# Message loops of a graph network turned by one pair across bodies, with a second engine making half of the one-hots

## The chip, the core and the metric

The kernel runs on one core of a Trainium2 chip. The metric is the device time of one execution in microseconds (us). Five engines work from queues of their own and meet through semaphores: TensorE (PE in the rows; PEld is its weight load), VectorE (DVE), ScalarE (ACT), GpSimd (POOL), which here issues the indirect gathers, and SyncE (SP), which issues the plain DMAs. A letter q behind an engine's name means its sequencer, the part that handles branches, register arithmetic, waits and register loads.

## What is computed

Four graph layers over 3125 nodes with 128 features and 50000 edges, each followed by a residual sum and a layer norm. The second one matters here. It runs two rounds of message passing:

```python
for w1, b1, w2, b2 in [(m0w1, m0b1, m0w2, m0b2), (m1w1, m1b1, m1w2, m1b2)]:
    h_src, h_dst = (node_emb[src], node_emb[dst])
    m_fwd = _mlp(jnp.concatenate([h_src, edge_emb, h_dst], axis=-1), w1, b1, w2, b2)
    m_bwd = _mlp(jnp.concatenate([h_dst, edge_emb, h_src], axis=-1), w1, b1, w2, b2)
    new_emb = node_emb + segment_sum(m_fwd, dst) + segment_sum(m_bwd, src)
    node_emb = _mlp(new_emb, aw1, ab1, aw2, ab2)
```

The first matrix product of the message MLP is taken at the nodes, so an edge only adds three rows (its source's, its destination's and its own) and takes the relu of the sum. The second product is taken after the segment sums.

## The kernel before

The edges are sorted by destination and cut into NCH = 432 chunks of 128 edges; all edges of a chunk have their destinations in one block of 128 nodes. Two chunks make a pair, PAIRS = 8 pairs (BODY = 16 chunks) make a body, and a message round has ITERS = 27 bodies. There are two rounds, so 54 bodies and 432 pairs in all. Every engine has its own loop over the 27 bodies (`message(L)` on each), with the eight pairs written out inside.

For pair n of body i:

- POOL gathers the source rows: two indirect DMAs of 128 rows of 1 KB (L758), into one of eight slots of `gat_sb`. It waits for `idx_ready` (the row numbers of half a body, copied into the ring `gring` by DVE) and for `summed` of the pair that used the slot one body earlier.
- DVE makes the two one-hots of the pair, `hot` (L1380): 128x128, one where the column is the destination's place in the block. This is done two pairs ahead, as `hot(i, n + 2)`.
- PE turns the one-hots, `turned(n + 1)` (L1910, two transposes), ACT copies them out of PSUM as bf16, `turned_out` (L1000), and PE multiplies them with three bf16 pieces of the destination block's table, `local_part(n)` (L1918, six matmuls). Which block it is comes from registers, filled from `blkrow` by a register load.
- DVE adds the edge's own rows to the gathered ones, `half_total` (L1391), then adds PE's result, `total` (L1404, semaphore `summed`). ACT takes the relu, `relu` (L1008).
- PE multiplies the first half of the result with the one-hots, `sums` (L1928, four passes), and DVE adds the product to the block's row of the accumulator, `add` (L1310, two instructions, the block again from registers).
- SP loads the edges' own rows for half a body (L633) and stores the second half of the messages for half a body (L639).

The order is written by hand. In body i, for n = 0 to 7, DVE runs: `hot(n + 2)`, `total(n)`, `half_total(n + 1)` (not for n = 7), `add(n - 1)` (not for n = 0); behind n = 4 it copies the row numbers of the next body's first half (L1305), at the end it runs `add(7)` and copies those of the second half. `half_total(i, 0)` stands at the body's start, behind a `tag` copy (L1398). PE runs `turned(n + 1)`, `local_part(n)`, `sums(n - 1)`, and `sums(7)` at the end. ACT runs `turned_out(n + 1)`, `relu(n - 1)`, and `relu(7)` at the end. DVE and PE each load the 16 block numbers of a body into 16 registers at its start (`block_numbers`, L1313 and L1846, one register load each). So all engines finish a body's pairs before they go over to the next body; only the gathers, the row numbers, the first transposed one-hots and `hot` reach across.

Of the kernel before, what the change touches and what calls it, by code (L numbers as in the profile page):

```python
# [16 lines left out]
P = 128  # L17
# [54 lines left out]
ARENA = 39100  # L72
# [28 lines left out]
def gnn_kernel(nc, src, dst, etype, x, ea, wpack, rows, out):  # L101
    ctx = ExitStack()
    with ctx:
# [182 lines left out]
        rows_in = table[:, 0:WIDE * D].rearrange("p (c f) -> p c f", f=D)  # L286
        c6 = take(2 * TYPES).rearrange("p (k t) -> p k t", k=2)
# [150 lines left out]

        class Message:

            def __init__(self, m, stored):
# [5 lines left out]
                self.onehot = sem(f"m{m}_onehot")  # L447
                self.turned = sem(f"m{m}_turned")
# [390 lines left out]
        def _(act):  # L839
# [146 lines left out]
            for L in layers:  # L986
# [16 lines left out]
                def relu(i, n):  # L1003
# [4 lines left out]
                    act.activation(hid[:, n, :, 0:2 * D], pre[:, n % 2, :, :], ACT.Relu).then_inc(L.relu, 1)  # L1008

                turned_out(0, 0)  # L1010
                with act.Fori(0, ITERS) as i:
# [55 lines left out]
        def _(dve):  # L1067
# [309 lines left out]
            def message(L):  # L1377
                def hot(i, n):
                    for k in range(2):
                        last = dve.tensor_scalar(onehot[:, n % 4, k, :], iota128[:, :],  # L1380
                                                 dloc[:, bass.ds(i * BODY + (2 * n + k), 1)], None, ALU.is_equal)
                    last.then_inc(L.onehot, 1)
# [25 lines left out]
                def add(i, n, blks):  # L1408
                    dve.wait_ge(L.mm, START + i * PAIRS + (n + 1))
                    for k in range(2):  # L1410
                        add_chunk(L.added, i * BODY + (2 * n + k), blks[2 * n + k], D,
                                  sum_ps[n % 2][:, k * D:(k + 1) * D])
# [6 lines left out]
                with dve.Fori(0, ITERS) as i:  # L1419
                    blks = block_numbers(i)  # L1420
                    tag(i, 0)
                    half_total(i, 0)
                    for n in range(PAIRS):
# [11 lines left out]
                    list_half(gring, srcidx, 1, i * BODY + (BODY + HALF), L.idx_ready)  # L1435
                dve.wait_ge(L.added, START + NCH)
# [191 lines left out]
        def _(pe):  # L1628
# [274 lines left out]

            def message(L):
# [219 lines left out]
```

## Time and profile before

| | us |
|---|---|
| median of 3 runs | 4851.66 (4847.74 to 4851.94) |
| the profiled execution, its own time | 4862.66 |
| its span | 4860.8 |
| first message round, first to last `total` | 1916 to 2552 |
| second message round | 2796 to 3434 |

The profiled execution is 11.0 us (0.23%) above the median, and 1.9 us of it lie outside its span. The two message rounds cover some 1275 us, a quarter of the span; the rest is sorting, the other gather passes and the node stages, in which the same lines run before and after. How to read a row: an instruction's line number is that of the kernel file, times are us from the span's start, and a bracket tells how long the engine sat idle before the instruction and what ended that.

### The profile page before, as it was taken

What the parts mean: (1) busy time and instruction counts of PE and PEld (TensorE: products, weight loads), DVE (VectorE), ACT (ScalarE), POOL (GpSimd) and SP (SyncE); (2) the same over time, 40 slices, a digit from 0 to 9 for tenths busy, and PEclk for the clock granted to TensorE, in tenths of its full rate; (3) what the DMA queues carried; (4) which work ended last, traced back from release to release, by engine and by line L of the source; (5) the groups of instructions that cost most, each with busy time, mean ns of one, the idle gap of its engine ahead of it and who ended that gap; (6) DMA issues with size and microseconds to landing.
All of it is one profiled execution on the core that took longest, in us unless ns stands there. A gap on an engine that the chain in (4) does not pass through costs nothing.

```text
span 4860.8 us, 90365 instructions
## 1 busy us (share of the span) xinstructions
PE 3621.3 (75%) x20284; PEld 2876.1 (59%) x20285; DVE 2552.3 (53%) x8257; ACT 1385.7 (29%) x3324; POOL 2742.3 (56%) x2814
## 2 busy tenths in 40 slices
PE   6986665888883786777767677776789888885777
PEld 4765554777763774555546545554666666664775
DVE  6333335656511376777764577777442444446355
ACT  2321120000011404333327533333563333333411
POOL 0157777777766702777757377676541655562720
PEclk9999895555556998888879988888896555555997
DMA  9234333222324983777786477778652111113983
GB/s 291 70 104 132 130 125 81 52 53 53 50 9 146 386 237 93 183 182 187 183 141 194 125 179 181 183 185 164 167 137 90 43 40 40 40 43 44 400 270 93
DMA packets 666453, 669.50 MB, mean 138 GB/s; under 512 B 117649, under 2 KB 542970, under 8 KB 666249
## 3 DMA queue, kind: packets, MB, share of 16 engines
q0 software_dynamic: 134688, 357.94, 27.8%
q1 hardware_dynamic: 531690, 310.62, 24.0%
q8 instruction: 39, 0.64, 0.1%
q14 instruction: 36, 0.29, 0.0%
HBM read 434.62 MB, written 233.72 MB: 137 GB/s over the span
## 4 chain that ended last, share of the span: by engine, by line
PE 30%; issue 19%; POOL 18%; DVE 14%; DMA 11%; DVEq 5%; ACT 3%; POOLq 0%; ACTq 0%; SPq 0%
POOL records L752 7%; POOL arena L758 5%; PE psum L1865 4%; PE psum L2005 4%; DMA arena<-table_uw,gather_index_ring 4%; PE psum L1881 3%; DVE arena L1310 3%; PE psum L1862 3%; POOL arena L824 2%; DMA arena<-backward_messages,run_of_lane 2%; DMA source_rows<-arena,run_written_by_lane 2%; DVEq L1313 2%; POOL source_rows L817 2%; PE psum L1874 2%; POOL arena L807 1%
## 5 line engine op out<-in xcount | busy, mean ns | idle before, releaser
L758 POOL DMA_INDIRECT arena<-table_uw,gather_index_ring x864 | 873.1, 1011 | 630.7 <-DVE gather_index_ring L1305 330.3
L1310 DVE TENSOR_TENSOR arena<-arena,psum 128x128 f32 (+1 forms) x1980 | 568.5, 287 | 474.5 <-PE psum L1865 163.6
L758 POOL DMA_INDIRECT arena<-table_y,gather_index_ring x432 | 408.4, 945 | 410.9 <-PE psum L1899 188.9
L758 POOL DMA_INDIRECT arena<-x_in_rows,gather_index_ring x432 | 426.2, 987 | 140.7 <-issue 115.5
L752 POOL DMA_INDIRECT records<-arena,sort_index_ring x392 | 381.9, 974 | 196.9 <-issue 118.6
L1928 PE MATMUL psum<-arena 128*128 128x128 f32 x1728 | 339.7, 324 | 192.4 <-ACT arena L1008 183.9
L1918 PE MATMUL psum<-arena 128*128 x2592 | 460.8, 320 | 0.0
L1928 PEld LDWEIGHTS psum<-arena 128*128 128x128 f32 x1728 | 252.1, 210 | 286.7 <-DVE arena L1310 244.7
L1000 ACT ACTIVATE arena<-psum 128x256 bf16<-128x256 f32 x434 | 166.4, 383 | 815.1 <-PE psum L1910 807.9
L1910 PE MATMUL psum<-ident,arena 128*128 128x128 f32 x868 | 220.6, 343 | 217.8 <-issue 109.0
L1918 PEld LDWEIGHTS psum<-arena 128*128 128x128 bf16 x2592 | 289.0, 111 | 108.7 <-issue 0.2
L1989 PE MATMUL psum<-arena 128*128 x2016 | 264.1, 295 | 117.0 <-DVE arena L1541 83.2
L817 POOL DMA_INDIRECT source_rows<-arena,run_written_by_lane x252 | 255.0, 1012 | 165.4 <-ACT arena L978 99.6
L1953 PE MATMUL psum<-arena 128*128 128x128 f32 x2016 | 280.7, 291 | 76.4 <-ACT arena L867 54.0
L1865 PE MATMUL psum<-arena 128*128 128x128 f32 x864 | 333.5, 490 | 0.0
L1989 PEld LDWEIGHTS psum<-arena 128*128 128x128 f32 x2016 | 253.9, 209 | 127.5 <-issue 127.2
L807 POOL DMA_INDIRECT arena<-backward_messages,run_of_lane x252 | 248.0, 984 | 143.2 <-issue 65.0
L1391 DVE TENSOR_TENSOR arena<-arena 128x512 f32<-128x512 f32 x432 | 297.4, 689 | 56.5 <-DMA arena<-table_uw,gather_index_ring 46.6
L1541 DVE TENSOR_SCALAR arena<-arena,lane_number 128x512 f32<-128x512 f32 x252 | 127.8, 507 | 361.5 <-DMA arena<-src_local_by_group 310.6
L1666 PE MATMUL psum<-arena 128*128 128x256 f32 x784 | 213.6, 419 | 137.1 <-DVE arena L1206 98.8
L1953 PEld LDWEIGHTS psum<-arena 128*128 128x128 f32 x2016 | 249.5, 196 | 107.6 <-ACT arena L867 79.8
L1404 DVE TENSOR_TENSOR arena<-arena,psum 128x512 f32<-128x512 f32 x432 | 294.7, 682 | 29.0 <-PE psum L1918 27.7
(296 smaller groups left out, 6941.6 us busy)
## 6 DMA issues: line engine op xcount, KB each, us to landing
arena<-src_local_by_group SPq DMA_DIRECT2D x252, 256.0 KB
backward_messages<-arena SPq DMA_DIRECT2D x108, 516.0 KB
arena<-source_rows SPq DMA_DIRECT2D x108, 512.0 KB
arena<-records SPq DMA_DIRECT2D x108, 512.0 KB, 4.3
source_rows<-arena SPq DMA_DIRECT2D x1, 27648.0 KB
arena<-table_uw,gather_index_ring POOLq DMA_INDIRECT x864
arena<-ea_in_rows SPq DMA_DIRECT2D x98, 128.0 KB
table_y<-arena SPq DMA_DIRECT2D x25, 384.0 KB
```

Of the source, the lines that this page charges most:

```text
L752: pool.indirect_dma_start(out=rec_dram, out_offset=bass.IndirectOffsetOnAxis(ap=srow[:, e:e + 1], axis=0), in_=staging[:, e, :], in_offset ...
L758: pool.indirect_dma_start(out=gat_sb[:, n, k, 0:wide], out_offset=None, in_=rows, in_offset=bass.IndirectOffsetOnAxis(ap=gring[:, 2 * n + ...
L807: pool.indirect_dma_start(out=hb_in[:, g % BACK_GROUPS, :], out_offset=None, in_=hb_runs, in_offset=bass.IndirectOffsetOnAxis(ap=run_idx[: ...
L817: pool.indirect_dma_start(out=xs_dram, out_offset=bass.IndirectOffsetOnAxis(ap=run_to[:, g:g + 1], axis=0), in_=src_rows_sb[:, n, :], in_o ...
L1310: dve.tensor_tensor(slot, slot, ps, ALU.add).then_inc(p_added, 1)
L1391: dve.tensor_tensor(pre[:, n % 2, :, :].rearrange("p k (d f) -> p k d f", d=2), gat_sb[:, n, :, :].rearrange("p k (d f) -> p k d f", d=2), ...
L1404: dve.tensor_tensor(pre[:, n % 2, :, :], pre[:, n % 2, :, :], pre_ps[n % 4][:, :].rearrange("p (k f) -> p k f", k=2), ALU.add).then_inc(L. ...
L1865: last = pe.matmul(sum_ps[n % 2][:, k * 256:k * 256 + D], onehot[:, n % 4, k, :], gat_sb[:, n, k, 0:D], start=True, stop=True)
L1918: last = pe.matmul(pre_ps[n % 4][:, k * 2 * D:(k + 1) * 2 * D], ot_bf[:, n % 4, k * P:(k + 1) * P], piece[:, bass.ds(blks[2 * n + k], 1), ...
L1928: last = pe.matmul(sum_ps[n % 2][:, k * D:(k + 1) * D], onehot[:, n % 4, k, :], hid[:, n, k, 0:D], start=True, stop=True)
L1953: last = pe.matmul(banks[g][:, 0:D], back_hot[:, (2 * g + e // 2) % 7, e % 2, :], hb_rows[:, g, e, 0:D], start=e == 0, stop=e == RUN - 1)
L1989: last = pe.matmul(banks[g][:, e * D:(e + 1) * D], src_hot[:, g, e * P:(e + 1) * P], p.nodes[:, bass.ds(blks[g], 1), :].rearrange("p a f - ...
```

## The change

The three `message` loops are turned by one pair, so that a body's last pair is finished inside the next body.

- DVE: `half_total(i + 1, 0)` moves from the start of body i + 1 into the place behind `total(i, 7)`; `add(i, 7)` moves into pair 0 of the next body. The row numbers of the second half are then copied behind `add(i, 6)`. The first and last bodies are written out, and the loop runs over the 25 between them.
- PE: `sums(i, 7)` moves into pair 0 of the next body. Block numbers are loaded two at a time: PE has one load of two registers ahead of each pair's `local_part` (issued behind the `local_part` before it), DVE has one in each `add`. That is eight loads of two registers for each body and engine in place of one of sixteen.
- One-hots: DVE makes the first of a pair, ACT the second, from two activations: Square of (place - column) into `dst_sq`, then Relu of (1 - that). ACT's part of a pair runs `turned_out(n + 1)`, `relu(n - 1)`, `square(n + 2)`, `hot(n + 2)`. PE's `turned` waits for both engines. ACT's wait for `mm` at the start of a pair asks for one pair more than before.
- The arena grows by 260 columns, 256 of them for `dst_sq`.

The core of the diff:

```diff
 # ACT
+                def square(i, n):
+                    act.activation(dst_sq[:, n % 2, :], iota128[:, :], ACT.Square, scale=-1.0,
+                                   bias=dloc[:, bass.ds(i * BODY + (2 * n + 1), 1)]).then_inc(L.squares, 1)
+                def hot(n, count):
+                    act.wait_ge(L.squares, count + (L.hot0 + 1))
+                    act.activation(onehot[:, n % 4, 1, :], dst_sq[:, n % 2, :], ACT.Relu, scale=-1.0,
+                                   bias=ones[:, 0:1]).then_inc(L.onehot_act, 1)
+                def body(i, first):
                     for n in range(PAIRS):
-                        act.wait_ge(L.mm, START + i * PAIRS + (n - 2))
+                        act.wait_ge(L.mm, START + i * PAIRS + (n - 1))
                         turned_out(n + 1, i * PAIRS + (n + 1))
-                        if n:
+                        if n or not first:
                             relu(i, n - 1)
-                    relu(i, PAIRS - 1)
+                        square(i, n + 2)
+                        hot(n + 2, i * PAIRS + (n + 2))
 # DVE
                 def hot(i, n):
-                    for k in range(2):
-                        last = dve.tensor_scalar(onehot[:, n % 4, k, :], iota128[:, :],
-                                                 dloc[:, bass.ds(i * BODY + (2 * n + k), 1)], None, ALU.is_equal)
-                    last.then_inc(L.onehot, 1)
+                    dve.tensor_scalar(onehot[:, n % 4, 0, :], iota128[:, :],
+                                      dloc[:, bass.ds(i * BODY + 2 * n, 1)], None, ALU.is_equal).then_inc(L.onehot, 1)
-                def add(i, n, blks):
+                def add(i, n):
+                    blks = nc.values_load_multi_w_load_instructions(
+                        blkrow[0:1, bass.ds(i * BODY + 2 * n, 2)], engines=DVE_ENGINE, min_val=0, max_val=NB - 1,
+                        skip_runtime_bounds_check_because="a chunk's block is a count of at most NB - 1 blocks")[1]
                     dve.wait_ge(L.mm, START + i * PAIRS + (n + 1))
+                def body(i, first=False, last=False):
                     tag(i, 0)
-                    half_total(i, 0)
+                    if first:
+                        half_total(i, 0)
...
                         if n < PAIRS - 1:
                             half_total(i, n + 1)
-                        if n:
-                            add(i, n - 1, blks)
+                        elif not last:
+                            half_total(i + 1, 0)
+                        if n or not first:
+                            add(i, n - 1)
                         if n == 4:
                             list_half(gring, srcidx, 0, i * BODY + BODY, L.idx_ready)
-                    add(i, PAIRS - 1, blks)
                     list_half(gring, srcidx, 1, i * BODY + (BODY + HALF), L.idx_ready)
 # PE
                 def turned(n, count):
                     pe.wait_ge(L.onehot, count + 1)
+                    pe.wait_ge(L.onehot_act, count + (L.hot0 + 1))
...
+                def body(i, first):
+                    blks = pair_blocks(i, 0)
                     for n in range(PAIRS):
                         turned(n + 1, i * PAIRS + (n + 1))
                         local_part(i, n, blks)
-                        if n:
-                            sums(i, n - 1, blks)
-                    sums(i, PAIRS - 1, blks)
+                        if n < PAIRS - 1:
+                            blks = pair_blocks(i, n + 1)
+                        if n or not first:
+                            sums(i, n - 1)
```

## Rows read from the trace of the kernel before

**Rows 1.** Stretches of the span: busy by engine (instructions), PE clock, DMA share, GB/s
```profile
2213.10:2218.10 5.00, 4.79 (x21) 3.40 (x22) 3.70 (x10) 1.28 (x3) 3.78 (x5) 0.50 0.89 162
2195.00:2211.00 16.00, 12.16 (x79) 8.34 (x77) 13.63 (x42) 6.05 (x13) 11.51 (x11) 1.00 0.70 182
2136.30:2250.30 114.00, 82.39 (x482) 57.94 (x480) 87.39 (x262) 36.62 (x80) 82.22 (x80) 0.85 0.77 185
```

**Rows 2.** GpSimd in order of time: first gathers of two bodies, five bodies apart
```profile
2136.31 1.43 POOL L758 DMA_INDIRECT arena<-table_uw,gather_index_ring  x1 [1.54 <-DVE arena L1404]
...
2250.36 1.43 POOL L758 DMA_INDIRECT arena<-table_uw,gather_index_ring  x1 [1.91 <-DVE arena L1404]
```

**Rows 3.** Groups of instructions, 1950 to 2480 us: busy, mean, idle before, releasers
```profile
L758 POOL DMA_INDIRECT arena<-table_uw,gather_index_ring x370 | 376.4, 1017 | 154.8 <-issue 100.2 <-DVE arena L1404 51.8 <-DVE gather_index_ring L1305 2.7
```

**Rows 4.** All engines in order of time: a pair, then a turn between bodies
```profile
2203.32 0.16 DVE L1305 COPY gather_index_ring<-src_rows 128x8 int32 x1
2203.39 0.48 DVE L1380 TENSOR_SCALAR arena<-iota,dst_local 128x128 f32<-128x128 f32 x2
2203.78 0.68 DVE L1404 TENSOR_TENSOR arena<-arena,psum 128x512 f32<-128x512 f32 x1
2203.92 0.44 PE L1910 MATMUL psum<-ident,arena 128*128 128x128 f32 x2
...
2204.24 0.93 PE L1918 MATMUL psum<-arena 128*128 x6
...
2204.40 0.38 ACT L1000 ACTIVATE arena<-psum 128x256 bf16<-128x256 f32 x1 [1.34 <-PE psum L1910]
2204.45 1.43 POOL L758 DMA_INDIRECT arena<-table_uw,gather_index_ring  x1 [1.62 <-DVE arena L1404]
2204.68 0.62 ACT L1008 ACTIVATE arena<-arena 128x512 f32<-128x512 f32 x1
...
2206.00 0.68 DVE L1404 TENSOR_TENSOR arena<-arena,psum 128x512 f32<-128x512 f32 x1
...
2208.58 0.68 DVE L1404 TENSOR_TENSOR arena<-arena,psum 128x512 f32<-128x512 f32 x1
...
2213.18 0.69 PE L1910 MATMUL psum<-ident,arena 128*128 128x128 f32 x2 [2.42 <-issue]
...
2215.26 0.69 DVE L1404 TENSOR_TENSOR arena<-arena,psum 128x512 f32<-128x512 f32 x1
```

**Rows 5.** The same view, GpSimd alone: the twelfth gather of the next body
```profile
2218.92 0.95 POOL L758 DMA_INDIRECT arena<-table_uw,gather_index_ring  x1 [0.30 <-issue]
```

**Rows 6.** Register loads and their durations: min/median/max, by line and stretch
```profile
L1846 PEldq TENSOR_LOAD <-block_of_chunk x23: 2174/2292/2676, 1959.6 to 2461.8; - x23
L1313 DVEq TENSOR_LOAD <-block_of_chunk x23: 1242/1517/1651, 1961.1 to 2463.8; - x23
L1846 PEldq TENSOR_LOAD <-block_of_chunk x25: 1102/1106/1111, 3799.0 to 4411.5; - x25
L1996 PEldq TENSOR_LOAD <-block_of_chunk x108: 587/592/612, 1706.0 to 4787.8; - x108
L560 SPq TENSOR_LOAD <-last_chunks x25: 472/510/519, 130.9 to 165.2; - x25
```

**Rows 7.** ScalarE's Square of 128 columns in the backward stage
```profile
L859 ACT ACTIVATE arena<-iota,arena x504: 385/388/404, 2562.3 to 3612.5; 128x128 f32<-128x128 f32 x168
```

**Rows 8.** Round one's first gather, and all uses of gathered rows
```profile
1909.15 0.97 POOL L758 DMA_INDIRECT arena<-table_uw,gather_index_ring  x1 [198.61 <-DVE gather_index_ring L1305]
...
L1391 DVE TENSOR_TENSOR arena<-arena x432: 678/687/768, 1913.7 to 3432.8; 128x512 f32<-128x512 f32 x144
```

**Rows 9.** DMA pieces of the chain that ended last: gathers, then a store
```profile
2072.93 6.80 DMA arena<-table_uw,gather_index_ring
...
2156.13 5.55 DMA arena<-table_uw,gather_index_ring
...
2553.28 4.70 DMA backward_messages<-arena
```

More of the change, by code:

```diff
@@ L71 @@
 ACCW = D + TYPES
-ARENA = 39100
+ARENA = 39360
 GROUPS = -(-NB // 4)
@@ L286, in gnn_kernel @@
         rows_in = table[:, 0:WIDE * D].rearrange("p (c f) -> p c f", f=D)
+        dst_sq = take(2 * P).rearrange("p (n f) -> p n f", n=2)
         c6 = take(2 * TYPES).rearrange("p (k t) -> p k t", k=2)
@@ L447, in __init__ @@
                 self.onehot = sem(f"m{m}_onehot")
+                self.onehot_act, self.squares = message_onehot_act, message_squares
+                self.hot0 = m * (NCH // 2 + 2)
                 self.turned = sem(f"m{m}_turned")
@@ L1429, in message @@
                             half_total(i, n + 1)
-                        if n:
-                            add(i, n - 1, blks)
+                        elif not last:
+                            half_total(i + 1, 0)
+                        if n or not first:
+                            add(i, n - 1)
                         if n == 4:
                             list_half(gring, srcidx, 0, i * BODY + BODY, L.idx_ready)
-                    add(i, PAIRS - 1, blks)
                     list_half(gring, srcidx, 1, i * BODY + (BODY + HALF), L.idx_ready)
+                body(0, first=True)
+                with dve.Fori(0, LASTI - 1) as j:
+                    body(j + 1)
+                body(LASTI, last=True)
+                add(LASTI, PAIRS - 1)
                 dve.wait_ge(L.added, START + NCH)
@@ L1902, in weighted, with pair_blocks @@
                 pe.wait_ge(p.turned_out, START + NCH // 2 + 2)
+            def pair_blocks(i, n):
+                return nc.values_load_multi_w_load_instructions(
+                    blkrow[0:1, bass.ds(i * BODY + 2 * n, 2)], engines=PE_ENGINE, min_val=0, max_val=NB - 1,
+                    skip_runtime_bounds_check_because="a chunk's block is a count of at most NB - 1 blocks")[1]
             def message(L):
@@ L1919, in local_part, with sums @@
                                              ot_bf[:, n % 4, k * P:(k + 1) * P],
-                                             piece[:, bass.ds(blks[2 * n + k], 1), :].rearrange("p a f -> p (a f)"),
+                                             piece[:, bass.ds(blks[k], 1), :].rearrange("p a f -> p (a f)"),
                                              start=at == 0, stop=at == 2)
                     last.then_inc(L.pre, 1)
-                def sums(i, n, blks):
+                def sums(i, n):
                     pe.wait_ge(L.relu, START + i * PAIRS + (n + 1))
@@ L1938, in message @@
                         local_part(i, n, blks)
-                        if n:
-                            sums(i, n - 1, blks)
-                    sums(i, PAIRS - 1, blks)
+                        if n < PAIRS - 1:
+                            blks = pair_blocks(i, n + 1)
+                        if n or not first:
+                            sums(i, n - 1)
+                body(0, True)
+                with pe.Fori(0, LASTI) as j:
+                    body(j + 1, False)
+                sums(LASTI, PAIRS - 1)
             def backward(L):
```

20 lines of the change are left out of this document (12 added, 8 removed).

## The prediction

> **What bounds the kernel now.** I read the stretches first, then GpSimd in order of time, then one pair and one turn between bodies, then the durations of the register loads.
>
> The stretch over five bodies [rows 1] has no full engine: DVE is busy 77%, PE 72%, POOL 72%, the DMA engines 77%. So the bound must be looked for inside the period. A body takes (2250.36 - 2136.31) / 5 = 22.81 us [rows 2]; the group of 370 gathers gives (376.4 + 154.8) / 370 x 16 = 22.97 [rows 3]. I use 22.9.
>
> Inside a body a pair costs 2206.00 - 2203.78 = 2.22 us, and DVE has no gap in it: two one-hots, `total`, `half_total`, two adds [rows 4]. At the turn between bodies the same step is 2215.26 - 2208.58 = 6.68 us [rows 4]. That is 4.46 more, in which PE drains, sits 2.42 us on "issue" [rows 4] (its register load takes 2.29 [rows 6]), and restarts at the lower clock: 0.50 of full speed (1.2 GHz) from 2213.1 to 2218.1 us, where it was 1.00 (2.4 GHz) before [rows 1]. Eight pairs at 2.22 would be 17.8 us.
>
> GpSimd has its own limit. Its 16 gathers stand 0.30 us apart [rows 5], 370 x 0.30 = 111 of the 154.8 us idle; the other 43.8 are waits. Without them a body costs (531.2 - 43.8) / 370 x 16 = 21.1 us [rows 3]. So the compute engines can drop by 5 us a body, but the gathers pay back only 1.8. This is the main point of the forecast.
>
> **The change, part by part, for one body.**
>
> *The turn.* It removes PE's drain, the two loads of 16 registers from the path, and the re-start of the chain. By the steps above up to 4.46 us, 17.8 left.
>
> *DVE.* Two one-hots take 0.39 until the next instruction starts [rows 4], so one saves 0.20: the pair falls to 2.02 us. It gains a register load in each `add`. The nearest rows are 0.51 for one register (SP), 0.59 for eight (PE), both between other work or DMAs, and for sixteen 1.11 on PE in a quiet stage, 1.52 on DVE and 2.29 on PE in the message rounds [rows 6]. Sixteen cost about two times eight, so the price goes by amount, and two registers should lie at the short end: 0.51 to 0.59, times 1.37 on DVE (1.52/1.11) at worst, 0.8. It is issued behind `half_total`, whose 0.69 [rows 8] hides it; if that cover is gone, it adds 0.1 to 0.8 a pair. I take 0.1: 2.1 us.
>
> *PE.* The pair's 12 matmuls are 12.16 / 79 x 12 = 1.85 us of work at the upper clock [rows 1]. The load of the next pair's two numbers stands in front of `sums`, so `sums`, the next `turned` and everything behind it are queued behind the load. Its cost is 0.51 to 0.59, or times 2.07 (2.29/1.11) 1.06 to 1.22; the far end is 2.29, if traffic and not the number of registers sets it [rows 6]. I take 0.6 in most pairs and 1.1 in the first few us behind each store, on average 0.8. Less 0.2, an estimate for the last matmul of `local_part` that still runs: 2.45 us a pair, 19.6 a body, and 0.3 for the loop's branch.
>
> *ACT.* It gains a Square (0.39 [rows 7]) and a Relu of the same size. I take 0.39 for it as well, between 0.38 (the copy) and 0.62 (the relu of 512) [rows 4]. The second waits for the first. This makes a ring with PE: `turned` to the start of the copy 0.48, copy to relu 0.28, relu 0.62 [rows 4], 0.39 + 0.39, two semaphores, about 2.3 us a pair, 18.4 a body. PE's new wait on ACT has `local_part` and `sums` behind it, and DVE waits for both; at 2.3 the ring stays under the gathers' 21.1 / 8 = 2.64. ACT's stricter wait on `mm` is free: `turned(n + 1)`, for which it waits anyway, stands behind that `sums` on PE.
>
> *GpSimd.* Nothing of it is changed: 21.1. But it hangs on two copies of row numbers. The first half's copy stands behind `half_total(5)`, `add(3)`. It ends at 2203.48, the first gather starts 0.97 later, the twelfth at 2218.92, 14.47 after that [rows 4, 5]. The gather then needs its landing time L, and DVE 0.69 + 0.46 + 0.16 + a wait of 0.1 = 1.4 to the next copy (0.46 is 2.22 - 0.39 - 0.68 - 0.69). The ring is 16.8 + L. L is at most 3.3 us for the first pair (second gather about 1910.4, first use 1913.7 [rows 8]), 5.55 in a usual piece of the chain and 6.80 in the longest [rows 9], so 20.1 to 22.4, seldom 23.6. The pieces of the chain are those of the eighth pair, beside a store; in the body shown the sixth pair was used without a wait. I take L = 4.4, halfway: 21.2.
>
> The second half's copy now stands behind `half_total(i + 1, 0)`, so behind the next body's first gather: 1.7 + L + 1.4, at most 8.7 us after the body's first gather (9.9 with L = 6.80). The ninth gather needs it after 10.6, by the same spacing. It hides, with 1 to 2 us to spare; without that cover each us late costs one.
>
> *SP.* The relu of a pair and `tag` wait for the store of a body ago, which now has four pairs, 10.6 us, where it had the turn as well. A store lands in 4.7 us [rows 9], so it hides. The DMA engines' 0.77 x 22.8 = 17.6 us of work [rows 1, 2] fit into 21.5.
>
> *The rest:* written-out first and last bodies, `dst_sq`, the first two squares: nothing, they stand beside the first gathers' landing; at worst 2 us a round.
>
> **The sum.** A body comes to the latest of 21.1 (GpSimd), 20.1 to 22.4 (row numbers), 19.9 (PE), 18.4 (ACT and PE), about 17.5 (DVE). Two limits at 21.1 and 21.2 with scatter give a little more than either: 21.5. The saving is 22.9 - 21.5 = 1.4 us, over 25 of the 27 bodies of each round (at the start and over the last chunks other things wait), 50 in all: 70 us. 4862.66 - 70 = 4792.7 for the profiled execution, and 11.0 less for the median: **4782 us**, 1.4% faster. Its own range, with bodies of 21.1 to 22.1 us, is 4762 to 4812.
>
> One rule of the Trainium skill speaks against many small loads: "DMA: Bandwidth & Descriptors", section "Latency and other measured facts", has a floor of about 600 ns for a register load. The row of one register at 0.51 lies near it [rows 6]. With 0.6 throughout, PE's pair would be 1.85 + 0.6 - 0.2 = 2.25 us and the result the same.
>
> **The rivals.**
>
> 1. *The gathers never wait.* Body 21.1, saving 1.8 x 50 = 90: 4762. For it: the compute engines' pairs are all shorter than 2.64. Chance 0.08.
> 2. *The loads or late landings take some of it.* With 1.14 in every PE load a pair is 1.85 + 1.14 - 0.2 = 2.8 us, a body 22.6; L = 5.55 gives 22.4. Saving 0.4 x 50 = 20: 4832. For it: PE's load took 2.29 in every body shown. Chance 0.16.
> 3. *No change within what can be told.* L at 5.9 in most bodies puts the ring of row numbers at 22.7 to 22.9, where the body is now: 4842 to 4861. Chance 0.12. About 0.2% (10 us) is what a measurement of this kernel can tell from no change.
> 4. *Slower: PE stays at the lower clock.* There 12 matmuls are 4.79 / 21 x 12 = 2.74 us [rows 1]; with the load of 0.6 less 0.2, 3.1 us a pair, 25.1 a body, +2.2 x 50 = 110: 4962. It decides from 2.86 us a pair (22.9 / 8) on. Against it: each body shown gets the upper clock back once PE is full, and the gap behind which it fell, 2.42 us, is taken away. For it: PE now gets about 0.5 us of waiting in every pair where it had 0.4. Chance 0.11. The page "TensorE: Matmul & The Clock Gate", section "The HAM clock gate", has it that the clock is throttled by idleness and released by activity. By that rule the change would keep it up, and the time would be that of the forecast.
> 5. *Slower: a load costs the same whatever its size.* 1.85 + 2.29 - 0.2 = 3.9 us a pair, 31.5 a body, +8.6 x 50 = 430: 5282. Against it: 0.59 against 1.11 in quiet stages. That would also be the case in which the change doesn't do what it says, a load shortened by loading less. Chance 0.05.
>
> The forecast has 0.48. Faster by over 0.2%: 0.48 + 0.08 + 0.16 = 0.72; within 0.2%: 0.12; slower: 0.16. The range takes in rivals 1 to 3 with a margin for the landing time and leaves most of 4 and all of 5 out: 4748 to 4885.
>
> **What would show it.** The first gathers of bodies 21 to 22 us apart; GpSimd's idle time near 0.30 a gather; the step of `total` across bodies like the one within; DVE waiting for landed gathers before `half_total` (that it is paced by them); PE's register loads at 0.5 to 1.2 us; PE's clock near 1.00 in the message rounds. Wrong would be a gap before PE's transposes put down to ACT's Relu or to "issue" over 2.64 us a pair, register loads over 1.2 us, waits of GpSimd for the copy of row numbers over 1 us a body, or a clock of 0.50 across bodies.

## The result, and the profile after

The changed kernel takes 4815.32 us (median of 4 runs, 4809.29 to 4817.80) against 4851.80 us before: a ratio of 0.9927, 95% interval 0.9914 to 0.9939. It is faster by 36.5 us, 0.75%, where 70 were forecast. The time lies in the range (4748 to 4885) and 3 us above the forecast's own range (4762 to 4812), between the forecast and rival 2 (4832). The profiled execution took 4816.26 us, 46.4 less than the one of before.

The stretch of round one in which bodies run evenly, of the kernel after, then GpSimd's group of gathers in it (columns as in [rows 1] and [rows 3]):

```profile
1950.00:2480.00 530.00, 367.05 (x2296) 258.73 (x2295) 389.52 (x1046) 304.41 (x764) 385.84 (x384) 0.95 0.76 188
```
```profile
L763 POOL DMA_INDIRECT arena<-table_uw,gather_index_ring x384 | 386.9, 1008 | 145.1 <-issue 98.1 <-DVE arena L1426 42.1 <-DVE gather_index_ring L1329 4.9
```

A body takes (386.9 + 145.1) / 384 x 16 = 22.17 us. [rows 3] gave 22.97 in the same way, so 0.80 us went, and 0.80 x 50 bodies = 40 us are about the whole gain. The forecast was 21.5. Counted as in the prediction, 384 x 0.30 = 115 of the 145.1 us idle are GpSimd's own spacing of gathers; the other 29.9 are waits, where there were 43.8 before. Most of them lie in the 42.1 us put down to L1426, `total`, the add of what TensorE wrote; that line had 51.8 us (L1404) in [rows 3]. So GpSimd's waits fell by a third only, though the turn that seemed to cause them is gone.

The waits of the other engines in that stretch (engine, line, waited for: us, times, longest):

```profile
PE psum L1967 <- ACT arena L1013: 69.2, 112, 1.2
DVE arena L1413 <- DMA arena<-table_uw,gather_index_ring: 46.5, 61, 3.1
DVE arena L1334 <- issue: 43.5, 71, 1.6
PE psum L1949 <- DVE arena L1403: 33.8, 49, 3.1
```

L1413 is `half_total`: VectorE now stands 46.5 us waiting for landed gathers. L1334 is `add`; its "issue" is the register load in front of it. One body shows the ring in which these waits lie. The kernel after, all engines in order of time; the first and the last row are first gathers of two bodies:

```profile
2195.50 1.24 POOL L763 DMA_INDIRECT arena<-table_uw,gather_index_ring  x1 [1.53 <-DVE arena L1426]
...
2202.55 0.95 POOL L763 DMA_INDIRECT arena<-table_uw,gather_index_ring  x1 [0.30 <-DVE gather_index_ring L1329]
2202.59 0.39 SPq L644 DMA_DIRECT2D backward_messages<-arena  x1
...
2205.49 0.72 DVE L1334 TENSOR_TENSOR arena<-arena,psum 128x128 f32 x2 [1.11 <-issue]
...
2205.71 0.52 PEld L1967 LDWEIGHTS psum<-arena 128*128 128x128 f32 x4 [1.42 <-issue]
...
2208.48 0.69 DVE L1413 TENSOR_TENSOR arena<-arena 128x512 f32<-128x512 f32 x1 [1.48 <-DMA arena<-table_uw,gather_index_ring]
...
2210.29 0.44 PE L1949 MATMUL psum<-ident,arena 128*128 128x128 f32 x2 [1.29 <-DVE arena L1403]
...
2210.75 0.68 DVE L1413 TENSOR_TENSOR arena<-arena 128x512 f32<-128x512 f32 x1
...
2212.78 0.68 DVE L1413 TENSOR_TENSOR arena<-arena 128x512 f32<-128x512 f32 x1
...
2214.96 0.69 DVE L1426 TENSOR_TENSOR arena<-arena,psum 128x512 f32<-128x512 f32 x1 [0.59 <-PE psum L1957]
...
2215.56 0.68 DVE L1413 TENSOR_TENSOR arena<-arena 128x512 f32<-128x512 f32 x1
...
2216.79 0.27 DVE L1329 COPY gather_index_ring<-src_rows 128x8 int32 x1
...
2218.04 1.13 POOL L763 DMA_INDIRECT arena<-table_uw,gather_index_ring  x1 [0.97 <-DVE arena L1426]
```

The copy of row numbers ends at 2217.06 and the next body's first gather starts 0.98 later. The wait is put down to `total`, which starts as the copy ends, yet the gather needs the numbers. Walk back from there. The copy stands behind `half_total` of the sixth pair (2215.56). That one does not wait for its gathers; it comes 7.08 us, three pairs of computing, after `half_total` of the third pair (2208.48), which does wait. The third pair's second gather was the one issued at 2202.55, in the same moment as a store (2202.59); it needed 5.9 us from its issue. The ring is 7.05 (six gathers) + 5.93 (landing beside the store) + 7.08 (three pairs) + 1.50 (to the end of the copy) + 0.98 = 22.54 us, this body's whole length. The turn is gone from the compute engines, but the list of rows for the next body is made too late to gather sooner.

The three pairs took 2.27, 2.03 and 2.78 us. The slow register loads of this body (1.44 us on VectorE, 1.24 on TensorE) began at 2203.8 and 2204.3, ahead of the third pair; those between 2206.0 and 2215.5 all took 0.53 to 0.54 us. The last of the three steps is long because TensorE is late: the delay of the third pair had left it idle for 1.29 us in front of its transposes at 2210.29, and from 2212.5 to 2215.5 it was granted the lower clock:

```profile
2209.00:2211.00 2.00, 0.71 (x6) 0.49 (x6) 1.70 (x6) 0.17 (x1) 1.46 (x2) 1.00 0.32 90
2212.50:2215.50 3.00, 3.00 (x15) 2.37 (x15) 2.27 (x7) 1.59 (x4) 2.39 (x3) 0.50 0.96 276
```

This is one body. In the 24 bodies of the stretch the third pair waits for its gathers in 12, for 0.67 us a body on average, the most of all pairs; the second waits in 13, the sixth and the eighth in 9 each. So the ring does not close through the same landing in every body.

The durations of the new register loads in the stretch 1950 to 2480 us (min/median/max in ns), kernel after; TensorE's, then VectorE's:

```profile
L1938 PEldq TENSOR_LOAD <-block_of_chunk x191: 532/538/1432, 1951.2 to 2478.5; - x191
```
```profile
L1431 DVEq TENSOR_LOAD <-block_of_chunk x190: 523/530/1814, 1952.9 to 2478.9; - x190
```

### The profile page after: what moved, and what is told of

It reads as the page before. It is cut to its first block, busy times and chain, and to the rows that moved or that the text cites. A ratio compares the mean times of both kernels' runs of the same rounds, so it can differ in the third digit from the quotient of the medians.

```text
span 4814.5 us, 92614 instructions
## 1 busy us (share of the span) xinstructions
PE 3531.6 (73%) x20284; PEld 2812.3 (58%) x20285; DVE 2493.2 (52%) x7821; ACT 1679.5 (35%) x4196; POOL 2734.9 (57%) x2814
## 4 chain that ended last, share of the span: by engine, by line
PE 30%; issue 17%; POOL 17%; DMA 15%; DVE 12%; DVEq 5%; ACT 3%; POOLq 0%; ACTq 0%; SPq 0%
POOL records L757 7%; DMA arena<-table_uw,gather_index_ring 6%; POOL arena L763 4%; PE psum L1898 4%; PE psum L2051 4%; PE psum L1914 3%; DVE arena L1334 3%; DMA arena<-src_local_by_group 3%; PE psum L1895 3%; POOL arena L829 2%; DMA arena<-backward_messages,run_of_lane 2%; DVEq L1431 2%; POOL arena L812 2%; DVE arena L1346 1%; DMA backward_messages<-arena 1%
## 5 line engine op out<-in xcount | busy, mean ns | idle before, releaser
L1334 DVE TENSOR_TENSOR arena<-arena,psum 128x128 f32 (+1 forms) x1980 | 569.3, 288 | 518.9 <-PE psum L1898 162.7
L1967 PE MATMUL psum<-arena 128*128 128x128 f32 x1728 | 330.8, 318 | 250.5 <-ACT arena L1013 148.4
L1967 PEld LDWEIGHTS psum<-arena 128*128 128x128 f32 x1728 | 245.8, 205 | 342.1 <-DVE arena L1334 167.0
L1957 PE MATMUL psum<-arena 128*128 x2592 | 421.7, 296 | 0.0
L1413 DVE TENSOR_TENSOR arena<-arena 128x512 f32<-128x512 f32 x432 | 297.9, 690 | 134.7 <-DMA arena<-table_uw,gather_index_ring 122.2
L2035 PE MATMUL psum<-arena 128*128 x2016 | 261.2, 291 | 121.2 <-DVE arena L1574 96.2
L1999 PE MATMUL psum<-arena 128*128 128x128 f32 x2016 | 279.6, 289 | 74.3 <-ACT arena L872 51.5
L1898 PE MATMUL psum<-arena 128*128 128x128 f32 x864 | 333.4, 489 | 0.0
L1957 PEld LDWEIGHTS psum<-arena 128*128 128x128 bf16 x2592 | 264.1, 102 | 115.1 <-issue 12.4
L1949 PE MATMUL psum<-ident,arena 128*128 128x128 f32 x868 | 192.2, 306 | 184.8 <-DVE arena L1403 162.2
L2035 PEld LDWEIGHTS psum<-arena 128*128 128x128 f32 x2016 | 248.6, 204 | 134.1 <-issue 133.7
L1999 PEld LDWEIGHTS psum<-arena 128*128 128x128 f32 x2016 | 247.2, 194 | 106.8 <-ACT arena L872 78.4
L1426 DVE TENSOR_TENSOR arena<-arena,psum 128x512 f32<-128x512 f32 x432 | 294.2, 681 | 12.7 <-PE psum L1957 10.9
```

The lines of the kernel that those rows point to most:

```text
L1334: dve.tensor_tensor(slot, slot, ps, ALU.add).then_inc(p_added, 1)
L1413: dve.tensor_tensor(pre[:, n % 2, :, :].rearrange("p k (d f) -> p k d f", d=2), gat_sb[:, n, :, :].rearrange("p k (d f) -> p k d f", d=2), ...
L1426: dve.tensor_tensor(pre[:, n % 2, :, :], pre[:, n % 2, :, :], pre_ps[n % 4][:, :].rearrange("p (k f) -> p k f", k=2), ALU.add).then_inc(L. ...
L1898: last = pe.matmul(sum_ps[n % 2][:, k * 256:k * 256 + D], onehot[:, n % 4, k, :], gat_sb[:, n, k, 0:D], start=True, stop=True)
L1957: last = pe.matmul(pre_ps[n % 4][:, k * 2 * D:(k + 1) * 2 * D], ot_bf[:, n % 4, k * P:(k + 1) * P], piece[:, bass.ds(blks[k], 1), :].rearr ...
L1967: last = pe.matmul(sum_ps[n % 2][:, k * D:(k + 1) * D], onehot[:, n % 4, k, :], hid[:, n % PAIRS, k, 0:D], start=True, stop=True)
```

## The experiments

Each ratio is to the kernel before, run on the same chip. The kernel before took 4864.19, 4865.77 and 4838.71 us on the three chips used here, and 4851.80 on that of the result. So ratios from different chips are compared only where they differ by clearly more than 0.5%; within a batch, times are compared directly.

**First batch (before: 4864.19 us)**

*The ring, taken out of the changed kernel.* Both copies of row numbers two pairs or more earlier.

```diff
# shortened
-                        if n == 4:
+                        if n == 2:
                             list_half(...)
-                    list_half(gring, srcidx, 1, ...)
+                        if n == 6:
+                            list_half(gring, srcidx, 1, ...)
```


> The changed kernel, with DVE's two copies of row numbers moved forward: the first half's from behind pair 4 to behind pair 2, the second half's from behind pair 7 to behind pair 6. In the changed kernel the first gather of a body still starts 0.98 us after the first copy, and a body takes 22.1 us where GpSimd without waits would take 21.1. Theory A (the ring through the row numbers sets the body): the copy then comes some 4 us earlier, GpSimd never waits for it, bodies of 21.1 to 21.4 us, 35 to 50 us less than the changed kernel: 4765 to 4780. Theory B (the pace of the pairs on PE, ACT and DVE, stretched by register loads, sets the body): the body stays at 22 us, GpSimd's waits move from the row numbers to the ring of gathered slots, within 8 us of the changed kernel's 4815.

Measured: 4760.14 us, 0.9781 (0.9765 to 0.9797). GpSimd in the same stretch:

```profile
L763 POOL DMA_INDIRECT arena<-table_uw,gather_index_ring x401 | 396.0, 987 | 125.6 <-issue 105.7 <-DVE gather_index_ring L1329 10.4 <-DVE arena L1426 9.5
```

(396.0 + 125.6) / 401 x 16 = 20.8 us a body, and the wait of 42.1 us on `total` is down to 9.5. That is somewhat beyond theory A (21.1 to 21.4 us a body). Moving two small copies on top of the change gives twice what the change gave. The ring was the bound.

*The same move in the kernel before.* If the ring bound it too, the gain must be like the one above.

> The kernel before, with the same two copies moved forward (behind pair 2 and behind pair 6), nothing else. It asks whether the row numbers held the kernel before as well. Its turn between bodies and eight pairs come to 17.8 + 4.5 = 22.3 us against 22.8 measured. Theory A: GpSimd's waits of 1.9 us a body go, but the compute engines need 22.3, so 0.4 us a body or 20 us less: 4832. Theory B: the compute engines were the bound already, 0 to 5 us less.

Measured: 4842.84 us, 0.9952 (0.9935 to 0.9969); bodies are 22.25 us (367.1 + 123.9 us for 353 gathers, 2010 to 2500 us):

```profile
L758 POOL DMA_INDIRECT arena<-table_uw,gather_index_ring x353 | 367.1, 1040 | 123.9 <-issue 94.4 <-DVE arena L1404 20.4 <-DVE gather_index_ring L1305 9.1
```

That is 21 us, against (0.9927 - 0.9781) x 4864 = 71 in the changed kernel. In the kernel before, the turn stood right beneath the ring: each hides the other. Turning the loops alone leaves the ring, the early copies alone leave the turn.

*VectorE makes both one-hots again* in the changed kernel; ScalarE's `square` and `hot` are left out.

```diff
-                    dve.tensor_scalar(onehot[:, n % 4, 0, :], ...)
+                    for k in range(2):
+                        last = dve.tensor_scalar(onehot[:, n % 4, k, :], ...)
```


> The changed kernel, with DVE making both one-hots of a pair again; no Square and Relu on ACT and no wait of PE on ACT for them. DVE's pair grows by 0.2 us. Theory A: nothing of this is on the ring but three pairs of DVE work, 0 to 0.6 us a body, so 0 to 30 us more than the changed kernel. Theory B with ACT's ring as the pace of the pairs (2.3 us): PE is freed of it, the pair falls to DVE's 2.2, 0 to 10 us less.

Measured: 4855.24 us, 0.9983 (0.9971 to 0.9995), against 0.9927 for the whole change on another chip. These ratios differ by 0.56%, hardly more than chips do; the bodies say it more clearly, (346.9 + 142.0) / 343 x 16 = 22.8 us (2010 to 2500 us) where the whole change has 22.2.

```profile
L763 POOL DMA_INDIRECT arena<-table_uw,gather_index_ring x343 | 346.9, 1011 | 142.0 <-issue 87.5 <-DVE arena L1422 48.7 <-DVE gather_index_ring L1323 5.8
```

So the loops turned and the registers by two, without the one-hots, gain hardly anything (9 us). VectorE's time in three pairs, which is a part of the ring, is the likely reason.

*One load of sixteen a body* on each engine. In the turned loop the adds lag by a pair, so VectorE's sixteen begin two columns ahead of the body.

```diff
# shortened; TensorE's part left out
-                def add(i, n):
-                    blks = values_load(blkrow[0:1, ds(i * BODY + 2 * n, 2)])
+                    blks = numbers(i * BODY - 2, BODY)      # once a body
```


> The changed kernel, with one load of 16 block numbers at the head of each body on PE and on DVE (DVE's begins two chunks earlier, as it adds the last pair of the body before) in place of eight loads of two. Loops still turned by one pair, ACT still makes every second one-hot. One load on PE took 2.29 us in the message rounds before, on DVE 1.52; the eight of two take 0.54 each when no store is under way and up to 1.4 and 1.8 beside one. If the small loads hide, as predicted, they are worth about 2 us of PE at the head of a body: 0.3 to 1.0 us a body, 15 to 50 us more than the changed kernel. If they are what stretches the pairs (theory B), this version is as fast or up to 20 us faster.

Measured: 4917.21 us, 1.0107 (1.0089 to 1.0125), 24.0 us a body: slower than before. The load that begins two columns off is the main cause, as the next batch shows, where it begins at a multiple of sixteen. Its durations, and the instruction behind one of them in order of time:

```profile
L1431 DVEq TENSOR_LOAD <-block_of_chunk x22: 4200/4924/5009, 1962.1 to 2467.2; - x22
```
```profile
2209.57 0.17 DVE L1420 COPY arena<-src_local 128x8 f32 x1 [5.44 <-issue]
```

4.92 us, where a load of sixteen on VectorE took 1.52 in [rows 6]. This run mixes two causes and says nothing of what small loads are worth; the next batch does that.

**Second batch (before: 4865.77 us)**

*Sixteens that begin at a multiple of sixteen*, on both engines; the pair of the body before, which `add` still owes, gets a load of two of its own.

```diff
+                    blks = block_numbers(i)      # TensorE and VectorE
...
-                            add(i, n - 1)
+                            add(i, n - 1, blks[2 * (n - 1):2 * n] if n else last_pair(i - 1))
```


> The changed kernel, with one load of 16 block numbers at the head of each body on PE and on DVE, both from a column that is a multiple of 16, and one load of two on DVE for the last pair of the body before. It repairs the version with DVE's load begun two columns earlier, in which that load took 4.9 us where one from a multiple of 16 took 1.1 to 1.5. Theory A (the register loads of two cost little, a load of sixteen costs its 1.1 to 2.3 us once a body on PE and 1.1 to 1.5 on DVE): bodies of 22.3 to 23.2 us against 22.1, 10 to 50 us more than the changed kernel. Theory B (the small loads stretch the pairs, by their 1.0 to 1.8 us beside a store): 10 to 30 us less than the changed kernel. In both the DVE stall of 5.4 us at the head of a body is gone, so it is clearly under the 4917 of the other version.

Measured: 4807.70 us, 0.9877 (0.9861 to 0.9894). Loading sixteen at a time is no worse than loading two, and by this ratio some 0.5% better, which is no more than two chips differ by. The third batch sorts this out.

*ScalarE's one-hots alone*, in the kernel before with its loops unturned:

> The kernel before, with ACT making every second one-hot, and nothing else: loops not turned, one load of 16 a body. DVE paces the pairs there, with 2.22 us and no gap. If DVE's saved 0.2 us a pair shows, the seven steps inside a body shrink by up to 1.4 us, but GpSimd's limit of 21.1 us and its waits for the row numbers leave 0.3 to 1.0 us a body: 15 to 50 us less than before. If the ring of ACT and PE (2.3 us) is slower than DVE, no change or up to 30 us more. Best guess 15 us less.

Measured: 4854.84 us, 0.9973 (0.9963 to 0.9982): 11 us, on the same chip as its comparison. Alone, the one-hots bring 11 us and the turned loops with loads of two bring 9; together they bring 36. Where one of the two limits is left, it hides most of what is taken from the other.

*Early copies, and the blank lanes spread.* The chain of waits of the changed kernel has slow pieces at the end of each round (start, us, what):

```profile
2451.99 4.43 DMA arena<-table_uw,gather_index_ring
2479.91 13.16 DMA arena<-table_uw,gather_index_ring
2496.64 26.31 DMA backward_messages<-arena
2531.90 4.47 DMA backward_messages<-arena
```

There the chunks are blank, and all their lanes gather row 0 of the table. The experiment has the early copies and gives each partition's blank lanes a row of its own.

```diff
# the early copies and a wait on the new semaphore count left out
+            pool.iota(run_blank[:, :, EW:EW + 1], [[0, RUN], [0, 1]], base=0, channel_multiplier=24, ...)
```


> The changed kernel with the two copies of row numbers behind pairs 2 and 6 (4760 us), and blank lanes that name 128 different source rows, 24 times the lane's number, in place of row 0; blank lanes have no destination, so nothing else changes. With the copies moved forward the bodies took 20.7 us, but the last step of a round grew from 31 to 41 and 47 us: a store of half a body landed only 26 to 31 us after its issue, beside gathers of chunks that are blank. If it is the repeated row that makes those gathers slow, the last step falls to about a normal body, 10 to 20 us less a round, some 20 to 50 us in all: 4710 to 4740. If it is something else (the store itself, the end of the tables), no change: 4755 to 4765.

Measured: 4693.65 us, 0.9642 (0.9626 to 0.9658), below the expected 4710 to 4740. Its chain has one gather and one store at the end of the round:

```profile
2455.17 5.83 DMA arena<-table_uw,gather_index_ring
2466.60 4.72 DMA backward_messages<-arena
```

The gather's piece went from 13.16 to 5.83 us. The store in this chain is the last of the round, which took 4.47 us in the changed kernel too. The slow store was the third from last, and VectorE's `tag` copy had to wait for it. That copy in the changed kernel, then the last three stores and the same copy in this run:

```profile
2522.98 0.17 DVE L1420 COPY arena<-src_local 128x8 f32<-128x8 f32 x1 [10.24 <-DMA backward_messages<-arena]
```
```profile
2444.82 22.16 SPq L644 DMA_DIRECT2D backward_messages<-arena  x3
...
2455.44 0.17 DVE L1422 COPY arena<-src_local 128x8 f32<-128x8 f32 x1
```

The copy no longer waits, so the store issued at 2444.82 had landed within 10.6 us, where its counterpart took 26.31. The early copies did not do that: with them alone the two pieces are 11.98 and 31.31 us. So the blank lanes that all read one row made both slow. And the even part of the round stays at (390.8 + 119.4) / 392 x 16 = 20.8 us a body:

```profile
L765 POOL DMA_INDIRECT arena<-table_uw,gather_index_ring x392 | 390.8, 997 | 119.4 <-issue 105.1 <-DVE gather_index_ring L1331 9.4 <-DVE arena L1428 4.9
```
```profile
1950.00:2480.00 530.00, 361.44 (x2396) 257.27 (x2397) 404.64 (x1102) 319.69 (x804) 396.00 (x399) 0.99 0.81 197
```

*A small store*, from one profile. Each store writes 2 of its 8 chunks, and the rest of that tensor is filled with blanks at the start, so messages are left out and the start is longer; only the bodies are read.

```diff
-                    sp.dma_start(hb_chunks[:, ds(chunk, HALF), :], hid[:, 4*h:4*h + 4, ...])
+                    sp.dma_start(hb_chunks[:, ds(chunk, 2), :],    hid[:, 4*h:4*h + 1, ...])
```


> The changed kernel, storing two chunks of each half body in place of eight (a quarter of the bytes; the messages of the other six chunks are left out, blank rows stand for them, written once at the start, which makes the start longer, so only the message rounds are compared). In the changed kernel the store is issued as the third pair's gathers start, these land 5.1 us after the second gather where those of the first and sixth pair take 2.8, and register loads beside a store take up to 1.4 us (PE) and 1.8 (DVE) where they take 0.54 elsewhere. Theory A (the store slows gathers and loads, and through the third pair the ring of row numbers): the third pair lands in 3 to 4 us, loads stay under 0.8, bodies of 20.7 to 21.4 us, 20 to 35 us less in each round. Theory B (pace of the pairs without loads): bodies stay at 22 us.

The span is 4860.9 us with the longer start. From 2050 to 2580 us a body takes (394.1 + 136.1) / 396 x 16 = 21.4 us, the upper end of theory A:

```profile
L764 POOL DMA_INDIRECT arena<-table_uw,gather_index_ring x396 | 394.1, 995 | 136.1 <-issue 99.9 <-DVE arena L1427 28.9 <-DVE gather_index_ring L1330 7.3
```

GpSimd's sixth gather, the store, and `half_total` of the third pair in one body:

```profile
2260.13 0.95 POOL L764 DMA_INDIRECT arena<-table_uw,gather_index_ring  x1 [0.30 <-issue]
2260.85 0.39 SPq L645 DMA_DIRECT2D backward_messages<-arena  x1
...
2264.89 0.69 DVE L1414 TENSOR_TENSOR arena<-arena 128x512 f32<-128x512 f32 x1
```

`half_total` comes 4.76 us after the issue of the gather and does not wait; in the kernel after it waited 1.48 us and came after 5.93. But that is one body. Over the stretch VectorE's waits did not all shrink:

```profile
DVE arena L1414 <- DMA arena<-table_uw,gather_index_ring: 49.9, 73, 2.9
DVE arena L1335 <- issue: 22.3, 98, 0.9
```

`half_total` waits for landed gathers as much as before (49.9 us in 24.8 bodies, 46.5 in 24), if less for the third pair (0.26 us a body instead of 0.67) and more for the sixth. The waits of `add` for its register load are what halved, from 43.5 to 22.3 us. So three quarters of the store's bytes cost 0.8 us a body (22.2 against 21.4), and the waits that shrank in the sum are those for register loads. The run does not part the two ways in which the store can act. TensorE's register loads tell the same of the store (2010 to 2600 us):

```profile
L1939 PEldq TENSOR_LOAD <-block_of_chunk x214: 532/537/587, 2024.2 to 2599.2; - x107
```

The longest is 0.59 us; in the kernel after it was 1.43. On VectorE the longest is 0.93 instead of 1.81. So it is the store beside them that makes some register loads slow; the gathers, which run on here, do not.

**Third batch (before: 4838.71 us)**

*Sixteens on VectorE only, and on TensorE only*:

> The changed kernel with VectorE's adds reading sixteen block numbers in one aligned register load a body (and two for the last pair of the body before), while TensorE keeps a small load of two for each pair. Which engine's small loads cost the 0.5% between the changed kernel (0.993 of before) and the one with sixteens on both engines (0.988)? Theory A: VectorE's, since it is the engine that lists the rows behind the adds, so its seven saved loads of 0.53 us lie in the ring; then this run gives 0.988 (4805 us) and its body is near 21.9 us. Theory B: TensorE's, since VectorE's load lies under the wait for half_total and the transfer; then this run gives 0.993 (4830 us), body 22.1.

> The mirror of the run before: TensorE reads sixteen in one load a body, VectorE keeps its loads of two for each pair. Theory A (VectorE's small loads are the ones that cost): 0.993 (4830 us), body 22.1. Theory B (TensorE's cost, above all the one that falls beside the store and took 1.4 us): 0.988 (4805 us), body 21.9. If both runs lie halfway, at 0.990, the cost is shared.

Measured: 4782.15 us, 0.9882 (0.9866 to 0.9899), for VectorE's; 4809.54 us, 0.9942 (0.9925 to 0.9958), for TensorE's. On one chip they lie 27 us apart, so theory A holds: it is VectorE's small loads that are worth replacing. With its sixteens a body takes (394.7 + 132.2) / 390 x 16 = 21.6 us, with TensorE's 21.95, with neither 22.17:

```profile
L763 POOL DMA_INDIRECT arena<-table_uw,gather_index_ring x390 | 394.7, 1012 | 132.2 <-issue 97.8 <-DVE arena L1426 29.2 <-DVE gather_index_ring L1329 5.2
```

That TensorE's small loads cost nothing is not shown, as replacing them changed its clock too. The two stretches, VectorE's sixteens first:

```profile
1950.00:2480.00 530.00, 367.94 (x2328) 256.66 (x2326) 389.61 (x1065) 309.15 (x776) 394.21 (x390) 0.96 0.77 191
```
```profile
1950.00:2480.00 530.00, 400.80 (x2304) 272.97 (x2302) 390.16 (x1052) 306.00 (x768) 384.70 (x384) 0.91 0.75 189
```

With TensorE's sixteens its clock is 0.91 where it is 0.96 with its small loads, and it is busy 401 us for fewer matmuls. TensorE loads once a body for 1.11 us instead of eight times for 0.54, and is granted less. Why was not tried.

*All that helped, together*: early copies, spread blanks, sixteens on both engines.

> All that helped, together: rows listed early, the blank lanes of the last gathers reading 128 different rows, and the sixteens on TensorE and VectorE in place of loads of two. Without the ring of row numbers GpSimd should be the bound of the body, its sixteen gathers with 1.25 us each and 0.48 once are 20.5 us; the body of early_spread was 20.9. Theory A (GpSimd bounds the body, the loads now cost nothing): within 0.2% of early_spread, 0.963 to 0.966 of before (4685 to 4700 us). Theory B (the loads still hold up GpSimd through the buffers of gathered rows): 0.2 us a body and 10 us on the first and last ones, 0.958 to 0.962 (4660 to 4680 us).

Measured: 4706.59 us, 0.9730 (0.9714 to 0.9746). Both theories miss: it was to be no slower than without the sixteens. TensorE's clock in the stretch is 0.93 where `early_spread` has 0.99:

```profile
1950.00:2480.00 530.00, 411.00 (x2397) 276.00 (x2396) 397.52 (x1101) 318.80 (x800) 399.78 (x395) 0.93 0.76 197
```

It is 13 us above `early_spread` in absolute time and 0.9% in the ratio. A body takes (400.6 + 120.3) / 395 x 16 = 21.1 us instead of 20.8, which over 50 bodies is as much. GpSimd does not wait longer; its gathers themselves take 1014 ns on average instead of 997. Why is open. It is not the chip alone: the next run, on the same chip, has 990 and is 18 us faster.

*VectorE makes both one-hots, with the early copies and the spread blanks.*

> early_spread with VectorE making both one-hots again: is ScalarE's share of them worth the same once the ring of row numbers is gone? With the ring it was worth 0.0056 of before (27 us). Theory A (compute pace is hidden under GpSimd's 20.9 us a body): 0.964 to 0.966, the one-hots cost nothing. Theory B (VectorE's pair rises from 2.0 to 2.3 us, eight of them and the body's extra work, 20 to 21 us, are beside GpSimd's own): 0.966 to 0.972 (4700 to 4730 us).

Measured: 4688.77 us, 0.9695 (0.9679 to 0.9711). The ratio falls in theory B's range, but the trace speaks for theory A: GpSimd's group gives (387.2 + 119.1) / 391 x 16 = 20.7 us a body, where `early_spread` has 20.8.

```profile
L765 POOL DMA_INDIRECT arena<-table_uw,gather_index_ring x391 | 387.2, 990 | 119.1 <-issue 105.4 <-DVE gather_index_ring L1325 9.1 <-DVE arena L1424 4.6
```

With GpSimd at its own pace nothing that VectorE saves is of use. In absolute time it is 5 us below `early_spread`, on the chip whose time for the kernel before was 27 us lower; whether the one-hots still bring anything at all stays open. The two best kernels, 4688.77 and 4693.65 us, beat the one before by 3.0% and 3.6% on their own chips, and the one after by 2.3% and 2.9%, if these ratios are set against its 0.9927.

## Why the prediction was half right

**What bounds it** was right: no engine is full, and of the 4.5 us that the turn gives up only a part reaches the gathers. Right too was that GpSimd's own pace is near 21 us; without the ring it measures 20.8.

**The step that failed** is the term "The ring is 16.8 + L ... I take L = 4.4: 21.2", and with it the body of 21.5. It followed the ring from the twelfth gather over the sixth pair's landing to the copy. But the sixth pair waits for its rows in 9 of 24 bodies only (the prediction had seen a body in which it did not, and still counted the landing). In the body shown what binds is the third pair, whose second gather is issued together with the store and takes 5.9 us; from there the ring runs at the compute engines' pace: three pairs, 7.1 us, the last of them with TensorE at the lower clock. That gives 22.5 in the body shown, and the average is 22.2, instead of 21.2. The saving is (22.97 - 22.17) x 50 = 40 us instead of 70.

Rival 2, with a body of 22.4 to 22.6, came nearer and named late landings; its loads of 1.14 us in every pair did not come, as TensorE's median is 0.54. The time lies in the range because the range took in rivals 2 and 3; the forecast's own sum missed.

Moving the copies away from the ring gave bodies of 20.8: that the place of the copy set the body is shown. A smaller store gave 21.4: that the store is a part of it is shown too, but how it divides between landings and register loads is not. Two of the prediction's own signs of being wrong were there, register loads over 1.2 us beside a store and waits of GpSimd of over 1 us a body (29.9 / 24 = 1.25).

**The turn** went as forecast. The gap on "issue" in front of TensorE's transposes, 51.1 us in 23 bodies before, is 13.2 us in 24, and its clock rose from 0.85 [rows 1] to 0.96 over the same 114 us (0.95 over 1950 to 2480): rival 4 is out. TensorE does not stand still for less time in all: its five longest kinds of wait come to 163.6 us in the stretch, the four it had before to 137.6. They are shorter and spread over the pairs. The page "TensorE: Matmul & The Clock Gate" of the Trainium skill, section "The HAM clock gate", ties the clock to activity; this trace agrees in that the clock fell behind the gap of 2.42 us in each body before, and rose to 0.96 on average with that gap gone.

**The price of a small load** was right, 0.51 to 0.59 forecast, 0.53 and 0.54 measured; rival 5 is out. The floor of about 600 ns that the Trainium skill gives ("DMA: Bandwidth & Descriptors", "Latency and other measured facts") is a tenth too high for it here. But the share of it that hides was wrong on VectorE. The prediction hid it under `half_total` and took 0.1 us a pair; the waits show 43.5 us on `add` in 24 bodies, (43.5 / 192 = 0.23 us a pair). Keeping the sixteens on VectorE, with small loads on TensorE, has 21.6 us a body where the change has 22.2.

**VectorE's saving** of 0.20 us a pair was right: pairs follow each other in 2212.78 - 2210.75 = 2.03 us where nothing is late. What the forecast held to be without effect, being under 21 us a body, is worth 11 us alone and more in the turned loop (bodies of 22.2 instead of 22.8).

**TensorE and ScalarE**: the ring of 2.3 us a pair didn't bind. The list of TensorE's waits has none for ScalarE's one-hots (L1021). Its wait on the messages' `relu` (L1013) is 69.2 us, at most 1.2 at a time, and part of it ends in truth with its own late register load, as at 2205.71, where the weight load shows 1.42 us on "issue". **The second half's copy** seems to hide: in the body shown the ninth gather (2206.74) starts 0.30 behind the eighth. **The store** of a body ago hides in the even bodies.

**The last bodies** of each round were left out of the saving, rightly. Their slow store (26.31 us) is about as long as before (29.91), and what stands behind it waits as it did; with the spread lanes it is off the chain, and the time went from 4760.14 to 4693.65 us, on two chips.

## What to carry to other kernels

When an engine waits for a list or a token that another engine writes in its spare time, follow that ring through every instruction in front of the write, and start it from the last place in the ring that really waits, not from the nearest landing. Where two limits stand close together (here the turn and the ring), removing one shows only the difference; try the cheap move of the other with it. And where padding lanes all read one row, try different rows: here it brought more than the change did.

## What the runs showed of the hardware

- A load of sixteen registers that begins two columns ahead of a multiple of sixteen took 4.92 us on VectorE, 4.5 times the aligned one (1.10 us, min/median/max below, from the kernel with VectorE's sixteens).

```profile
L1337 DVEq TENSOR_LOAD <-block_of_chunk x25: 1096/1101/1579, 1954.4 to 2479.3; - x25
```

- The 2.29 us that TensorE's load of sixteen took in every body before [rows 6] is not its price. In the body of [rows 4] it began at 2210.5, just behind the issue of a store at 2210.09. In the kernel with TensorE's sixteens, where two of the loads began 7.1 and 9.9 us behind the issue of a store, it is 1.11 in the middle and 1.14 at most.

```profile
L1879 PEldq TENSOR_LOAD <-block_of_chunk x24: 1102/1110/1140, 1954.0 to 2460.2; - x24
```

- Where the gathers' lanes all read one row, a gather's piece of the chain took 13.16 us instead of 5.83, and a store beside them 26.31 instead of at most 10.6.
- TensorE's clock came out lower with one register load of 1.11 us a body than with eight of 0.54 (0.91 against 0.96 on one chip, and 0.93 against 0.99 without the ring, on two chips).
